# Splitting ScalarE's edge products around the conversions, moving row-sum pieces, and interleaving a two-tile update on VectorE in a four-layer graph network kernel

### Which function is being tuned?

```python
def layer0(inp, adj, W, a, wtrans):                  # inp = relu(layernorm(x))
    h = inp @ W
    e = leaky_relu(h @ a[:F] + (h @ a[F:]).T, 0.2)   # one score for each edge
    attention = softmax(where(adj > 0, e, -1e12), axis=1)
    negative = -softmax(where(adj > 0, -e, -1e12), axis=1)
    return elu(concat([attention @ inp, negative @ inp], axis=1) @ wtrans)
x = x + layer0(relu(layernorm(x)), adj, ...)
x = x + relu(normalized(adj) @ relu(layernorm(x)) @ W1 + b1)     # layer 1 needs the row sums of adj
# layers 2 and 3: two more such products with adj
```

### What was edited?

ScalarE writes the first four products of the next chunk ahead of the two conversions of the present one, and the other two or three behind them; before, all six or seven stood behind. The row-sum pieces, one in each chunk before, now stand two in the first chunk, one in the second, one in the third and none in the fourth. VectorE's update of a pair's two tiles is written step by step for both tiles in turn, not tile by tile; it waits for both tiles' exponentials at the start and keeps its intermediate result in `z0` in place of the one `w_res`.

```diff
+        EARLY = 4
+        ROWS_AT = ((0, 1), (2,), (3,), ())
@@
-                def products(m, r, k, c):
+                def products(m, r, k, c, part=None):
                     lo, hi = CHUNKS[c]
                     n = NC * m + c
-                    if c == 0 and not (isinstance(m, int) and m == 0):
-                        a.wait_ge(e_here[r], 16 * (k + r))
-                    if not isinstance(n, int) or n >= 2:
-                        a.wait_ge(lo_done, 2 * n - 2)
-                    settle()
-                    for j in range(lo, hi):
+                    if part != 1:
+                        if c == 0 and not (isinstance(m, int) and m == 0):
+                            a.wait_ge(e_here[r], 16 * (k + r))
+                        if not isinstance(n, int) or n >= 2:
+                            a.wait_ge(lo_done, 2 * n - 2)
+                        settle()
+                    first, last = {None: (lo, hi), 0: (lo, lo + EARLY), 1: (lo + EARLY, hi)}[part]
+                    for j in range(first, last):
                         made = a.activation(blocks(gb, c)[:, j - lo, :], e_tile[:, r, :], ACT.Copy, scale=expc[:, 0, j:j + 1])
-                    made.then_inc(g_done, 1)
+                    if part != 0:
+                        made.then_inc(g_done, 1)
@@
                     for c in range(NC):
+                        ahead = c < NC - 1 or not known or m < PAIRS - 1
+                        after = (m, r, k, c + 1) if c < NC - 1 else (m + 1, 1 - r, k + r, 0)
+                        if ahead:
+                            products(*after, 0)
                         if c == NC - 1:
                             divide(m - 1, 1 - r)
                         high_minus(m, c)
@@
                             for p in range(2):
                                 elu_exp(2 * m - 4 + p, p)
-                        if c < NC - 1:
-                            products(m, r, k, c + 1)
-                        elif not known or m < PAIRS - 1:
-                            products(m + 1, 1 - r, k + r, 0)
-                        add_row(m, r, c)
+                        if ahead:
+                            products(*after, 1)
+                        for n in ROWS_AT[c]:
+                            add_row(m, r, n)
@@
-                def elu(t, p):
-                    xt = xs[:, bass.ds(t, 1), :].rearrange("p a f -> p (a f)")
-                    v.wait_ge(ex_done, t + 1)
-                    settle()
-                    v.scalar_tensor_tensor(w_res[:], z0[:, p, :], 0.0, xt, ALU.max, ALU.add).then_inc(xc, 1)
-                    v.wait_ge(xc, 2 * t + 1)
-                    v.scalar_tensor_tensor(xt, ex[:, p, :], -1.0, w_res[:], ALU.add, ALU.add).then_inc(x_done, 1)
-                    v.wait_ge(x_done, t + 1)
-                    settle()
-                    v.bn_stats(stats[:, bass.ds(t, 1), :], xs[:, bass.ds(t, 1), :]).then_inc(xc, 1)
+                def elu(m):
+                    def rows_of(t):
+                        return xs[:, bass.ds(t, 1), :].rearrange("p a f -> p (a f)")
+                    v.wait_ge(ex_done, 2 * m + 2)
+                    settle()
+                    for p in range(2):
+                        v.scalar_tensor_tensor(z0[:, p, :], z0[:, p, :], 0.0, rows_of(2 * m + p), ALU.max, ALU.add).then_inc(xc, 1)
+                    for p in range(2):
+                        v.wait_ge(xc, 4 * m + 1 + p)
+                        settle()
+                        v.scalar_tensor_tensor(rows_of(2 * m + p), ex[:, p, :], -1.0, z0[:, p, :], ALU.add, ALU.add).then_inc(x_done, 1)
+                    for p in range(2):
+                        v.wait_ge(x_done, 2 * m + 1 + p)
+                        settle()
+                        v.bn_stats(stats[:, bass.ds(2 * m + p, 1), :], xs[:, bass.ds(2 * m + p, 1), :]).then_inc(xc, 1)
...
```

More of the change, by code:

```diff
@@ L1774, in pair @@
                             if c == 1:
-                                for p in range(2):
-                                    elu(2 * m - 4 + p, p)
+                                elu(m - 2)
                         if known and m == PAIRS - 1 and c == 1:
@@ L1786, in _ @@
                 low1(0, 4)
-                for p in range(2):
-                    elu(t + p, p)
+                elu(PAIRS - 2)
                 row_sizes(1)
@@ L1795, in _ @@
                 low1(8, 12)
-                for p in range(2):
-                    elu(t + 2 + p, p)
+                elu(PAIRS - 1)
                 row_sizes(2)
```

### Where does the old version spend its time?

One profiled execution on the slowest core, in us unless ns is written; L12 is line 12 of the kernel. 1 busy time (PEld: TensorE's weight loads), 2 busy tenths in 40 slices (PEclk: granted clock), 3 DMA queues, 4 the chain that ended last, 5 costly groups with the idle time before them and its releaser, 6 DMA issues.

```text
span 993.4 us, 19079 instructions
## 1 busy us (share of the span) xinstructions
PE 941.2 (95%) x7105; PEld 689.5 (69%) x7105; DVE 770.4 (78%) x1164; ACT 516.5 (52%) x882; POOL 92.8 (9%) x180
## 2 busy tenths in 40 slices
PE   8889999999999999999999998999979979999995
PEld 8457788888888888888887444555668855555552
DVE  7688899999999999999997786566457774666664
ACT  6476799888888889888887611111110001111110
POOL 4100010101001001010021000000004330000000
PEclk9889999999999999999999998999989999999998
DMA  4905175474666647547333235555555535666642
GB/s 173 125 11 75 10 104 81 46 100 74 57 85 86 65 66 100 82 43 108 42 55 144 111 126 206 197 188 186 188 177 203 206 104 181 211 212 211 210 151 63
DMA packets 39882, 120.79 MB, mean 122 GB/s; under 512 B 4604, under 2 KB 24597, under 8 KB 39701
## 3 DMA queue, kind: packets, MB, share of 16 engines
q1 hardware_dynamic: 27653, 97.94, 28.0%
q0 software_dynamic: 10944, 21.30, 23.4%
q10 hardware_dynamic: 1232, 0.85, 0.3%
HBM read 169.48 MB, written 14.50 MB: 185 GB/s over the span
## 4 chain that ended last, share of the span: by engine, by line
PE 44%; DVE 34%; issue 10%; ACT 7%; DVEq 1%; DMA 1%; POOL 0%; ACTq 0%; POOLq 0%
PE f_ya L1476 14%; PE f_ya L1414 12%; DVE f_wm L1660 9%; DVE f_gb L1661 7%; PE f_ya L1464 6%; DVE f_s_mat L1666 6%; ACT f_gb L1025 4%; DVE f_s_mat L1671 2%; PE f_ya L1250 2%; PE f_yb L1357 2%; PE f_yb L1385 2%; ACT f_s_mat L1035 2%; PE f_yb L1250 1%; PE f_yb L1299 1%; PE f_ya L1299 1%
## 5 line engine op out<-in xcount | busy, mean ns | idle before, releaser
L1299 PE MATMUL f_ya<-f_x_mat,f_s_mat 128*128 128x257 f16 x2028 | 334.5, 273 | 11.7 <-DVE f_s_mat L1671 6.9
L1299 PE MATMUL f_yb<-f_x_mat,f_s_mat 128*128 128x257 f16 x2028 | 333.2, 273 | 0.0
L1299 PEld LDWEIGHTS f_ya<-f_x_mat,f_s_mat 128*128 128x128 f16 x2028 | 193.3, 98 | 41.7 <-issue 17.5
L1299 PEld LDWEIGHTS f_yb<-f_x_mat,f_s_mat 128*128 128x128 f16 x2028 | 198.2, 98 | 24.9
L1025 ACT ACTIVATE f_gb<-f_e_tile,f_expc 128x256 f32<-128x256 f32 x338 | 139.7, 493 | 0.0
L1828 DVE SCALAR_TENSOR_TENSOR f_gb<-f_gb 128x1664 f32<-128x1664 f32 x52 | 97.5, 1886 | 26.5 <-DMA f_gb<-adj_dram 26.5
L1660 DVE TENSOR_TENSOR f_wm<-f_gb,f_a 128x1792 f32<-128x1792 f32 (+1 forms) x52 | 98.2, 1888 | 16.3 <-ACT f_gb L1025 14.5
L1035 ACT ACTIVATE f_s_mat<-f_wm 128x1792 f16<-128x1792 f32 (+1 forms) x52 | 82.7, 1590 | 49.4 <-DVE f_wm L1660 49.2
L1666 DVE SCALAR_TENSOR_TENSOR f_s_mat<-f_wm,f_s_mat 128x1792 f16<-128x1792 f32 (+1 forms) x52 | 98.4, 1892 | 6.0 <-ACT f_s_mat L1035 2.2
L1671 DVE SCALAR_TENSOR_TENSOR f_s_mat<-f_gb,f_s_mat 128x1792 f16<-128x1792 f32 (+1 forms) x52 | 98.0, 1885 | 0.2 <-issue 0.2
L1661 DVE SCALAR_TENSOR_TENSOR f_gb<-f_gb,f_a 128x1792 f32<-128x1792 f32 (+1 forms) x52 | 98.1, 1887 | 0.0
(11 more groups left out here) (184 smaller groups left out, 929.8 us busy)
## 6 DMA issues: line engine op xcount, KB each, us to landing
f_gb<-adj_dram SPq DMA_DIRECT2D x52, 832.0 KB, 5.5
f_a<-f_a_dram SPq DMA_DIRECT2D x23, 832.0 KB, 4.6
f_wm<-f_a_dram SPq DMA_DIRECT2D x16, 832.0 KB, 4.5
f_rows<-adj_dram POOLq DMA_DIRECT2D x24, 416.0 KB, 7.2
f_a<-adj_t_dram POOLq DMA_DIRECT2D x26, 224.0 KB, 9.9
f_a_dram<-f_a SPq DMA_DIRECT2D x26, 224.0 KB, 3.6
f_a<-adj_t_dram POOLq DMA_DIRECT2D x26, 192.0 KB, 8.3
f_a_dram<-f_a SPq DMA_DIRECT2D x26, 192.0 KB, 4.6
```

The costliest lines, as they stand in the source:

```text
L1299: return pe.matmul(bank[:, 0:F + 1], s_mat[:, j, side, i], x_mat[:, j, x_side, 0:F + 1], start=start, stop=stop)
```

### How long did it take before?

| | |
|---|---|
| median of 3 runs | 993.16 us (993.0 to 995.17) |
| the profiled execution | 995.02 us, span 993.4 us, mean granted TensorE clock 0.978 |
| TensorE matmul (PE) | busy 941.2 us (95%) |
| VectorE (DVE) | busy 770.4 us (78%) |
| ScalarE (ACT) | busy 516.5 us (52%) |
| chain that ended last | PE 44%, DVE 34%, issue 10%, ACT 7% |
| layer 0's matmuls (line 1299) | first at 63.1 us, last at 540.0 us |

### What was predicted before the run?

VectorE was taken to bound layer 0; its period becomes 35.46 - 1.11 - 0.5 + 0.3 = 34.15 us, then TensorE bounds at about 34.3. The gain is capped at 11 us; forecast 982.4 us, range 979.0 to 987.5.

### Did it help?

The edit saved 1.3% of the run time.

The changed kernel takes 979.85 us (median of 4 runs, 979.24 to 980.08) against 993.08 us for the kernel before (991.26 to 995.17): 13.2 us less, ratio 0.9865 with a 95% interval of 0.9845 to 0.9885. Run again beside other kernels it took 979.52 us against 994.05 us, ratio 0.9854 (0.9837 to 0.9870).

A forecast was written before the change was run, and what follows sets the result against it.

The forecast's parts named there:

- TensorE and VectorE run almost level, VectorE sets the pace from about 190 us on: Layer 0, about 190 to 540 us: VectorE's 35.46 us a pair sets the pace, against TensorE's 34.1 to 34.3 us.
- TensorE loses about 1.1 us a pair in ten pairs, so the gain is capped at 11 us: Layer 0: the gain cannot exceed what TensorE lost, 1.1 us in each of ten pairs, 11 us.
- 1.11 us for the products goes, which stood behind the exponentials and a row piece: Each pair's first chunk: VectorE's 1.11 us wait for products behind exponentials and a row piece, taken off its period.
- About 0.25 us twice in the update: Two-tile update: statistics wait about 0.25 us twice for the sum just written; 0.5 us taken off VectorE's period.
- Two row pieces cost VectorE 0.3 us more in the second chunk: Two row pieces of 1.57 us in the first chunk delay the second's conversion, some 0.3 us beyond the present 0.16.
- The strongest way to slower: the doubled row pieces hold ScalarE's stream: Every pair: doubled row pieces or a late row load cost 2.5 us at the second chunk; period 36.4, about 1002 us.
- half-way case: Row pieces cost 0.8 us at the second chunk, leaving VectorE's period at 34.7 us and a gain of 7 us.
- TensorE then sets the pace: Layer 0 after the change: VectorE at 34.15 us is level with TensorE, which sets the pace at about 34.3 us.
- Later layers only shift: Layers after layer 0: they only shift in time; no size was given.

### Why was the prediction right, and which of its terms were off?

The main cause: ScalarE's products of the next chunk no longer all stand behind its two conversions, so VectorE no longer waits 1.11 us for them in each pair, and TensorE, which waited for VectorE's results, is full (321 matmuls in 35 us in place of 310). With only the split done, the kernel took 980.11 us against 993.29, ratio 0.9874 (0.9860 to 0.9889), which is the gain of the whole change (0.9865). With everything but the split, it took 995.55 us against 992.38, slower than before.

- **"TensorE and VectorE run almost level, VectorE sets the pace from about 190 us on."** Right. TensorE was short of some 11 matmuls in each 35 us and is short of none now (321). Leaving out a sixth of the matmuls saved only 4.1 us before the change and 6.7 us after it, so TensorE was not the limit before, and VectorE stands close behind it now.
- **"TensorE loses about 1.1 us a pair in ten pairs, so the gain is capped at 11 us."** The mechanism was right, the size was not. A pair costs TensorE 34.02 us (312 x 35 / 321), not up to 34.3, so the loss was 35.46 - 34.02 = 1.44 us in each pair once TensorE's queue had run dry. The forecast shows no working for the 34.3 us that it used; its own row of 320 matmuls in 35 us gives 34.1. Layer 0's matmuls became 13.1 us shorter (476.5 to 463.4), which is 1.44 us in about nine pairs. This is the step that put the forecast at 982.4 us, 2.5 us above the measured 979.85.
- **"1.11 us for the products goes, which stood behind the exponentials and a row piece."** The wait is gone from the profile after, but the reason was misread. The products of a pair's first chunk stood behind the two conversions of the chunk before, and ScalarE waited 0.20 and 0.17 us for VectorE ahead of those two, so the row piece and the division in front of them held nothing up; the exponentials belong to another chunk. The change moves products ahead of the conversions, so the term came out all the same.
- **"About 0.25 us twice in the update."** Too small: the update went from 2.92 to 2.01 us. The forecast counted the listed idle before the statistics and not that operations that depend on nothing just written also start closer together. But this term is nearly worthless by itself: with the update alone the kernel took 992.15 us against 993.29, ratio 0.9994 (0.9983 to 1.0006), since VectorE then waited 0.60 us for the third chunk's products. And with row pieces and update both as before, the split alone kept the whole gain. The update pays only where the moved row pieces have made VectorE slower: taking it back out of the whole change cost 5.5 us (984.98 against 979.52).
- **"Two row pieces cost VectorE 0.3 us more in the second chunk."** Too small, 0.47 us: the wait went from 0.16 to 0.63 us. These two errors had opposite signs, which was luck, and VectorE's period came out at 33.82 us where 34.15 was forecast. Neither error moved the time: the layer was as long, within 0.1 us, at a period of 33.68 us (row pieces back at one to a chunk) as at 33.82, since TensorE was full.
- **"The strongest way to slower: the doubled row pieces hold ScalarE's stream."** The mechanism is real, but it cost 0.47 us and not 2.5, and the profile after shows no wait of ScalarE for a row load. Moving the row pieces alone made the kernel slower, 998.62 us against 993.29. In the whole change their 0.63 us is hidden under TensorE's floor: with the pieces put back at one to a chunk the ratio is 0.9858 (0.9840 to 0.9875), the same within its interval. They add nothing to the gain. The forecast's half-way case, a period of 34.7 us and a gain of 7 us, was met by the whole change with the update tile by tile: 34.72 us, and a gain of 9 us (984.98 against 994.05).
- **"TensorE then sets the pace."** Right, and it caps the gain. With fewer matmuls the change is worth 18.7 us in layer 0, with all of them 13.1.
- **"Later layers only shift."** Not quite. Layer 1 was 3.1 us shorter in the profiled execution (see the last section), layers 2 and 3 were 0.3 and 1.0 us longer. What lengthened layer 3 was not looked into.

A thing that the prediction had no term for: VectorE's lead. In the second pair, which has no two-tile update yet, VectorE needs 30.59 us with the split alone and TensorE 34.0, so VectorE runs ahead. With the split alone VectorE needs 34.47 us a pair, 0.45 more than TensorE, and still no matmul is missing up to 478 us: the lead pays for it. It takes a period above about 34.3 to 34.4 us to cost time in a layer of 13 pairs (a line drawn through five kernels with longer periods gives 34.3, and the split alone, which had 1.1 us more lead, lost only 0.6 us at 34.47).

### What carries over to other kernels?

When an engine that runs strictly in order has slack before one task and its consumer waits after it, moving part of a later task into that slack can be the whole gain; here four activations moved ahead of two conversions were worth 13 us, while 0.9 us a pair saved on the waiting engine itself was worth nothing next to that wait, and nothing that can be shown next to the split alone (978.23 us with it, 980.11 without). Before adding up savings on the engine that sets the pace, find the next wait that each saving runs into (another engine's products, then TensorE's own 34.02 us) and stop counting there. Two nearly level engines in a loop of few rounds have a lead to spend: compare the period's deficit times the rounds with the lead, not the two periods alone.

### What did the runs show of the hardware?

**A wait on one's own last result costs VectorE time.** The same six operations on two tiles took 2.92 us tile by tile, with 0.25 us idle before each statistics operation, and 2.01 us in turn, where operations on alternate tiles follow one another every 0.34 us although each lasts 0.42 us. (In turn, the intermediate result also stands in another buffer; that was not tried by itself.) The Trainium skill, "VectorE: DVE Perf Modes", says in the section "The DRAIN you can't avoid", of a chain of copies, that a semaphore after each costs nothing extra, and advises in the section "Rules for kernel authors" to count operations and not semaphores. Here the number of operations was the same and 0.91 us of 2.92 went, so for operations that need the result just written the measurement decides otherwise.

**The same wait of TensorE went with a lower clock in some executions and not in others.** Ten to twenty us into layer 1, TensorE waits for the features of the last tiles. Stretches of the kernel before, from layer 1's first matmul:

```profile
540.10:550.10 10.00, 10.00 (x49) 4.54 (x47) 7.10 (x25) 7.03 (x19) 1.06 (x1) 1.00 0.87 339
550.10:560.10 10.00, 7.68 (x29) 2.98 (x27) 7.39 (x25) 8.45 (x23) 1.18 (x1) 0.83 0.01 2
```

The same stretches of the kernel after:

```profile
526.60:536.60 10.00, 10.00 (x49) 4.56 (x48) 6.18 (x24) 8.26 (x21) 0.00 (x0) 1.00 0.86 339
536.60:546.60 10.00, 9.20 (x43) 4.00 (x42) 6.99 (x22) 8.66 (x22) 1.18 (x1) 1.00 0.00 1
```

Before, TensorE had one wait of 2.3 us there, and the granted clock of the stretch was 0.83, a mean of its two levels of 2.4 and 1.2 GHz; after, the wait was 0.8 us, the clock stayed at 2.4 GHz, and 43 matmuls started instead of 29. But the longer wait does not always go with a lower clock. The same stretch with the row pieces alone moved:

```profile
554.10:564.10 10.00, 7.68 (x37) 3.30 (x35) 7.39 (x26) 8.46 (x23) 1.18 (x1) 1.00 0.00 1
```

Of the six executions with all matmuls and a wait of 2.3 or 2.8 us there, four show 0.83 (the kernel before, with the split alone, with the update alone, and the whole change without its update) and two show 1.00 (the kernel before with the row pieces alone moved, and the whole change without its split); the three with a wait of 0.8 us show 1.00. So the shorter wait gave 1.5 us; that it spared the clock is not shown.

The likely reason for the shorter wait is that VectorE is already idle when layer 0 ends. DVE after:

```profile
526.94 0.16 DVE L1695 TENSOR_SCALAR f_den<-f_ya 128x1 f32<-128x1 f32 x1 [3.15 <-PE f_yb L1307]
```

DVE before:

```profile
541.99 0.16 DVE L1687 TENSOR_SCALAR f_den<-f_ya 128x1 f32<-128x1 f32 x1 [0.18 <-DVE f_col L1733]
```

Counted from the last start of a layer 0 matmul in `f_ya` (526.2 and 539.6 us), the last pair's divisors begin 0.7 us after it now and 2.4 us after it before. The three executions profiled with split and interleaved update together (the whole change twice, and once with the row pieces put back) had layer 1 at 197.6 to 198.3 us; the six others with all matmuls had 199.4 to 202.0. The granted clock differs in another stretch too, 60 to 70 us into layer 1, with 0.76 before and 0.96 after, so what of the 3.1 us is the wait's and what the clock's stays open. This was read from the traces and not tried by itself.
